# FitzHugh-Nagumo attention kernel: tanh ahead of the squares, squares in f16, cubes by halves

## The chip, the cores and the metric

The kernel runs on the 8 cores of one Trainium2 chip, one sequence of the batch on each core, with no exchange between them. The time is in device microseconds and is that of the slowest core. Engines are named as the profile names them: PE multiplies matrices (PEld is its weight load), ACT evaluates functions, DVE and POOL work element by element, SP issues DMAs.

## The reference

Per sequence, 128 time steps of 256 oscillators are integrated by Runge-Kutta steps, and the trace of `q` goes through an attention block with a residual; its sum with the input goes through a second small attention and a gated feed-forward layer. The change touches the first part only:

```python
def _derivative(q, p, drive, coupling, bias):
    i_couple = jnp.tanh(q) @ coupling.T
    dq = q - q ** 3 / 3.0 - p + drive + i_couple + bias
    dp = EPSILON * (q + ALPHA - BETA * p)
    return (dq, dp)
...
def scan_fn(carry, drive):
    q, p = carry
    q, p = _rk4_step(q, p, drive, coupling, bias)   # DT = 0.01, four derivatives
    return ((q, p), q)
(_, _), q_trace_tbn = jax.lax.scan(scan_fn, (q0, p0), drive_tbn)   # 128 steps
```

## The kernel before

The kernel does not walk through the 128 steps. It starts from a guess of the whole trajectory and improves it in three **sweeps** (`SWEEPS = 3`, r = 0, 1, 2), followed by one finer correction. A tile holds 128 oscillators as partitions and time along the row (128 or 129 elements); the 256 oscillators are two such halves, c = 0 and c = 1. `qc[r]` is the trajectory that sweep r starts from; `qc[0]` and `qc[1]` are f16, `qc[2]` is f32.

One sweep is a ring around four engines, and the lines are those of the program text and the profile:

- ACT (L613 to L638): for each half a square `csq` (L616) and a `tanh` `cth` (L618), then for both halves together the growth factors `cgrow` (L620, exp of `cprod`); in sweeps 0 and 1 a copy `qt`. Sweep 0 is followed by preparations that sweep 1 waits behind in ACT's queue: `still`, `c_neg`, `c_fine`, `c_third`, three `gam` copies, `alpha` (L610 to L635).
- DVE (L710 to L762): `cprod` (L711), the product of neighbouring points; the cubes `ccub` = `csq` times `qc` (L714), one instruction for both halves; `cadd` (L756), which takes the sum out of PSUM; and two scans (L761), one for each half, that solve the linear recurrence and give `qc[r+1]`. In sweep 0 the coupling matrix is cast to f16 (`c_16`, printed as `c`, L729) between the cubes and `d_hi`.
- PE (L861 to L893): into one PSUM bank, the product with `m1`, the drive `d_hi`, four 128-column products of the coupling matrix with `cth` per half (L833), and last the cubes, added by an identity (`diag`, L829) in two 256-column products. `cps_done` after the last one releases `cadd`. Weight folds (L267), which do not depend on the sweeps, stand between sweeps 1 and 2 and ahead of the `cth` products of sweep 2.

Each engine runs its instructions in the order of the program, and semaphores counted in that order connect them: `csq_done` and `cth_done` count halves, `ccub_done` counts sweeps. Nothing schedules at run time. Behind the last scan come the finer correction, the attention and the feed-forward layer, where PE, DVE and ACT wait for each other in turn, and the write of the result. Four checks of the trajectory follow; if one is not met, a plain step-by-step loop does the work again.

Of the kernel before, what the change touches and what calls it, by code (L numbers as in the profile page):

```python
# [6 lines left out]
P = 128  # L7
B, T, N = 8, 128, 256
NC = N // P
# [45 lines left out]
UNIT = 256.0  # L55
# [25 lines left out]
ALU = mybir.AluOpType  # L81
# [8 lines left out]
def fhn_attention_ffn(nc, x_feat, x_tok, small_in, cond_row, coupling_t, wq_t, wk_t, wv_t,  # L90
                      wo, wq2_t, wk2_t, wo2, w_gate_up_t, w_down_t, out):
    with ExitStack() as ctx:
        def sb(name, shape, dt=F32):
            return ctx.enter_context(nc.sbuf_tensor(name, shape, dt))
# [57 lines left out]
        qc = [sb(f"qc{r}", [P, NC, T + 2] if r < 2 else [P, NC, T + 1], F16 if r < 2 else F32) for r in range(SWEEPS + 1)]  # L152
        q_end = qc[SWEEPS]
        qt = sb("qt", [P, 2, N], F16)
        csq = sb("csq", [P, 2, NC, T + 1])
        cth = sb("cth", [P, SWEEPS, NC, T + 2], F16)
        ccub = sb("ccub", [P, 2, NC, T + 1], F16)
        cprod = sb("cprod", [P, 2, NC, T])
        cgrow = sb("cgrow", [P, 2, NC, T])
        cadd = sb("cadd", [P, 2, NC, T])  # L160
# [435 lines left out]
        @block.scalar  # L596
        def _(act):
            nc.scalar.preload_act_table_set("exp_and_others")  # L598
            act.wait_ge(s["cond_in"], 16)
            nc.scalar.activation(decay[:, :], cf[:, :], ACT.Square, scale=GUESS_DECAY ** 0.5).then_inc(s["decay_done"], 1)  # L600
            act.wait_ge(s["decay_done"], 1)
            act.wait_ge(s["t_done"], 1)
            for c in range(NC):
                nc.scalar.activation(guess[:, c, :], minus_t[:, :], ACT.Exp, scale=decay[:, c:c + 1]).then_inc(s["guess_done"], 1)

            def weighed_rows():
                act.wait_ge(s["np_done"], 1)
                act.wait_ge(s["rate_done"], 3)
                for c in range(NC):
                    nc.scalar.activation(still[:, c, :], np_row[:, 0:T], ACT.Identity, bias=bias_e[:, c:c + 1],  # L610
                                         scale=v_rate[:, c:c + 1]).then_inc(s["still_done"], 1)

            for r in range(SWEEPS):  # L613
                for c in range(NC):
                    act.wait_ge(s["cq_done"], NC * r + c + 1)
                    nc.scalar.activation(csq[:, r % 2, c, :], qc[r][:, c, 0:T + 1], ACT.Square,  # L616
                                         scale=(DT / 6.0) ** 0.5 / UNIT).then_inc(s["csq_done"], 1)
                    nc.scalar.activation(cth[:, r, c, 0:T + 1], qc[r][:, c, 0:T + 1], ACT.Tanh, scale=1.0 / UNIT).then_inc(s["cth_done"], 1)  # L618
                act.wait_ge(s["cprod_done"], r + 1)
                nc.scalar.activation(cgrow[:, r % 2, :, :], cprod[:, r % 2, :, :], ACT.Exp, bias=step_bias[:, :],  # L620
                                     scale=-DT / (UNIT * UNIT)).then_inc(s["cgrow_done"], 1)
                if r < 2:
                    act.wait_ge(s["qt_psum"], r + 1)
                    nc.scalar.activation(qt[:, r, :], psum[:, 3, 0:N], ACT.Copy, scale=1.0 / UNIT).then_inc(s["qt_done"], 1)
                if r == 0:
                    weighed_rows()
                    act.wait_ge(s["ct_in"], 16)
                    act.wait_ge(s["c_16_done"], 1)
                    nc.scalar.activation(c_neg[:, :, :], c_16[:, :, :], ACT.Copy, scale=-1.0).then_inc(s["c_neg_done"], 1)
                    nc.scalar.activation(c_fine[:, :, :], ct[:, :, :], ACT.Copy, scale=HALF_H * UNIT).then_inc(s["c_fine_done"], 1)  # L630
                    nc.scalar.activation(c_third[:, :, :], c_16[:, :, :], ACT.Copy, scale=1.0 / 3.0).then_inc(s["c_third_done"], 1)
                    for to, times in ((gam_u, 1.0 / UNIT), (gam_u_neg, -1.0 / UNIT), (gam_neg, -1.0)):
                        nc.scalar.activation(to[:, :], gam[:, :], ACT.Copy, scale=times).then_inc(s["gammas"], 1)
                    for c in range(NC):
                        nc.scalar.activation(alpha[:, c, :], np_row[:, 0:T], ACT.Copy, scale=a_rate[:, c:c + 1]).then_inc(s["alpha_done"], 1)  # L635
                if r == 1:
                    act.wait_ge(s["at_mid_done"], 2)
                    nc.scalar.activation(mc[:, :], at_mid[:, :], ACT.Copy, scale=-W_RATE * BETA).then_inc(s["mc_done"], 1)  # L638
            nc.scalar.activation(open_at[:, :, :], cprod[:, (SWEEPS - 1) % 2, :, :], ACT.Identity, bias=ones[:, 0:1],
                                 scale=-1.0 / (UNIT * UNIT)).then_inc(s["open_at_done"], 1)  # L640
            act.wait_ge(s["gap_done"], 1)
            nc.scalar.activation(bent_d[:, :, :], gap[:, :, :], ACT.Square, scale=EDGE ** -0.5).then_inc(s["bent_done"], 1)
            act.wait_ge(s["cth_done"], NC * SWEEPS)
            nc.scalar.activation(th_sq[:, :, :], cth[:, SWEEPS - 1, :, 0:T], ACT.Square, scale=GAP ** -0.5).then_inc(s["th_sq_done"], 1)
            act.wait_ge(s["th_sq_done"], 1)
            nc.scalar.activation(edge[:, :, :], th_sq[:, :, :], ACT.Identity, bias=edge_bias[:, :]).then_inc(s["edge_done"], 1)

            for c in range(NC):
                act.wait_ge(s["cq_done"], NC * SWEEPS + c + 1)
                nc.scalar.activation(th[:, c, :], q_end[:, c, :], ACT.Tanh, scale=1.0 / UNIT).then_inc(s["th_done"], 1)  # L650
                nc.scalar.activation(sq[:, c, :], q_end[:, c, :], ACT.Square, scale=1.0 / UNIT).then_inc(s["sq_done"], 1)
            act.wait_ge(s["q_tok_psum"], 1)
            nc.scalar.activation(q_tok[:, :], psum[:, 3, 0:N], ACT.Copy, scale=-SUM_P / 3.0 * HALF_H).then_inc(s["q_tok_done"], 1)
            fold_out(act, 2, wqk[:, :, :].rearrange("p c n -> p (c n)"), psum[:, 7, :])
            act.wait_ge(s["both_sq_done"], 1)
            nc.scalar.activation(grow[:, :, :], both_sq[:, :, :], ACT.Exp, bias=step_bias[:, :], scale=-HALF_H).then_inc(s["grow_done"], 1)
            nc.scalar.preload_act_table_set("natural_log_exp_and_others")
            for c in range(NC):
                act.wait_ge(s["dq0_done"], c + 1)
                nc.scalar.activation(dq_sq[:, c, :], dq0[:, c, 0:T], ACT.Square,  # L660
                                     scale=(2.0 ** 10 * UNIT / 2.0 * DT) ** 0.5 / UNIT / UNIT ** 0.5).then_inc(s["dq_sq_done"], 1)
            act.wait_ge(s["dqt_psum"], 1)
            nc.scalar.activation(dqt[:, :], psum[:, 3, 0:N], ACT.Copy, scale=-1.0 / UNIT).then_inc(s["dqt_done"], 1)
            scaled_q(act, tail)
            fold_out(act, 3, wvo[:, 0, :], psum[:, 1, 0:N])
            nc.scalar.activation(beta_part[:, :], psum[:, 1, 0:N], ACT.Copy, scale=bet[:, 0:1]).then_inc(beta_out, 1)
            tail_act(act, tail)
            act.wait_ge(s["dq1_done"], NC)
            act.wait_ge(s["dq_turn_done"], 1)
            checks = ((dq1[:, :, 1:T + 1], 1.0 / (SETTLED * UNIT)), (dq_turn[:, :, :], 1.0 / (TURNED * UNIT)),  # L670
                      (sq[:, :, :], 1.0 / INSIDE ** 2), (swing[:, :, :], DT / (CURVED * UNIT ** 3)))
            for i, (of, scale) in enumerate(checks):
                nc.scalar.activation(ok_sq[:, i, :, 0:of.shape[-1]], of, ACT.Square, scale=scale,
                                     accum_out=ok_sum[:, i:i + 1]).then_inc(s["ok_sums"], 1)

        @block.vector
        def _(dve):
# [33 lines left out]
                nc.vector.tensor_tensor(cprod[:, r % 2, :, :], qc[r][:, :, 0:T], qc[r][:, :, 1:T + 1], ALU.mult).then_inc(s["cprod_done"], 1)  # L711

            def cubed(r):
                nc.vector.tensor_tensor(ccub[:, r % 2, :, :], csq[:, r % 2, :, :], qc[r][:, :, 0:T + 1], ALU.mult).then_inc(s["ccub_done"], 1)  # L714

            squared(0)
            nc.vector.tensor_scalar(v_rate[:, :], cf[:, :], -DRIVE * SUM_P / 6.0 * (1.0 - TO_Q), DRIVE * SUM_P / 6.0 * P_SHIFT, ALU.mult,
# [5 lines left out]
            nc.vector.tensor_tensor(at_both[:, 0:T], at_n[:, 0:T], at_n[:, 1:T + 1], ALU.add).then_inc(s["at_n_done"], 1)  # L723
            dve.wait_ge(s["at_n_done"], 2)
            nc.vector.tensor_scalar(m1[:, :], at_both[:, 0:T], -COUPLE, None, ALU.mult).then_inc(s["m1_done"], 1)
            dve.wait_ge(s["csq_done"], NC)
            cubed(0)
            dve.wait_ge(s["ct_in"], 16)
            nc.vector.tensor_scalar(c_16[:, :, :], ct[:, :, :], COUPLE, None, ALU.mult).then_inc(s["c_16_done"], 1)  # L729
# [3 lines left out]
            for r in range(SWEEPS):  # L733
                if r:
                    squared(r)
                    dve.wait_ge(s["csq_done"], NC * (r + 1))
                    cubed(r)
                if r == 0:
                    dve.wait_ge(s["at_n_done"], 1)
# [87 lines left out]
        def _(pe):  # L827
# [28 lines left out]
            for r in range(SWEEPS):  # L856
# [23 lines left out]
                if r == 0:  # L880
                    pe.wait_ge(s["d_hi_done"], 1)
                    add(to, PLUS, d_hi[:, :, :])
                pe.wait_ge(s["ccub_done"], r + 1)
                add(to, PLUS, ccub[:, to, :, 0:T])
                add(to, PLUS, ccub[:, to, :, 1:T + 1], stop=True).then_inc(s["cps_done"], 1)
                if r == 0:
                    keep_warm(2, WARM[2])
                    pe.wait_ge(s["consts"], 2)
# [233 lines left out]
```

## Time and profile before

| | before |
|---|---|
| median of 3 runs | 47.17 us (47.09 to 47.38) |
| profiled execution, whole | 47.12 us |
| its span, slowest core | 45.2 us (cores 45.0 to 45.2) |
| busy: PE, DVE, ACT, POOL | 85%, 64%, 60%, 15% of the span |
| chain that ended last: PE, ACT, DVE, issue, DMA | 50%, 17%, 17%, 6%, 5% |
| granted PE clock | full (1.000) on all cores and in all 40 slices |

The profile is of one execution. The difference of 1.9 us between its span and its whole time lies before the first and behind the last instruction. In the rows further down, a timeline row begins with the start in us and the time from the first start to the last end of the instructions merged into it ("x4"); "idle before" and its releaser stand in brackets. Instructions of DVE and ACT overlap at their ends, so that two in a row can start less than their duration apart.

### The profile page before, as it was taken

The page shows a single profiled execution, that of the slowest core. Times are in us where ns is not written, and L with a number is a line of the kernel's source. Part 1 is how long each engine was busy: PE and PEld are TensorE (multiplying, and loading weights), DVE is VectorE, ACT ScalarE, POOL GpSimd, SP SyncE. Part 2 cuts the span into 40 slices and gives each one's busy share as a digit, 9 for nine tenths or more (in the row PEclk, how much of TensorE's full clock was granted, in tenths as well). Part 3 has the DMA queues.
Part 4 walks back from the last instruction along what each step waited for, and adds up shares of the span by engine and source line. Part 5 has one row for each costly group of instructions (what it writes and reads, how often), then busy time and mean ns, then how long its engine had stood idle before and what let it go on. Part 6 is the DMA issues. An engine that isn't in the chain of part 4 may idle for free.

```text
span 45.1 us, 901 instructions; the slowest of 8 cores (45.0 to 45.2 us)
## 1 busy us (share of the span) xinstructions
PE 38.3 (85%) x289; PEld 27.1 (60%) x289; DVE 28.9 (64%) x110; ACT 27.0 (60%) x84; POOL 6.7 (15%) x24
## 2 busy tenths in 40 slices
PE   0999959669999999998999998799699899699710
PEld 0342346348888999577789554387157558588300
DVE  2997979998979999969952764941820004920250
ACT  3738999994799579994034661331589434991000
POOL 4689930000000000000000080420000000000000
PEclk9999999999999999999999999999999999999999
DMA  0049999998998999776100000000000000000002
GB/s 0 7 53 242 291 242 298 279 169 99 236 248 305 305 363 341 254 320 283 65 0 0 0 0 0 0 0 0 0 0 0 0 15 0 0 0 0 0 23 94
DMA packets 1908, 5.11 MB, mean 113 GB/s; under 512 B 352, under 2 KB 1008, under 8 KB 1648
## 3 DMA queue, kind: packets, MB, share of 16 engines
q1 hardware_dynamic: 1904, 5.06, 40.9%
q8 instruction: 2, 0.03, 0.3%
q14 instruction: 2, 0.02, 0.1%
HBM read 4.93 MB, written 0.13 MB: 112 GB/s over the span
## 4 chain that ended last, share of the span: by engine, by line
PE 50%; ACT 17%; DVE 17%; issue 6%; DMA 5%; DVEq 0%; ACTq 0%
PE psum L397 8%; PE psum L267 6%; DMA small<-in_small_in 5%; PE psum L833 5%; PE psum L366 4%; PE psum L293 3%; PE psum L350 2%; PE psum L829 2%; ACT still L610 2%; PE psum L343 2%; PE psum L312 2%; PE psum L279 2%; ACT csq L616 2%; PE psum L374 2%; PE psum L330 2%
## 5 line engine op out<-in xcount | busy, mean ns | idle before, releaser
L264 PE MATMUL psum<-warm 128*128 128x512 f16 x21 | 7.8, 480 | 1.1 <-DVE warm L678 1.1
L264 PEld LDWEIGHTS psum<-warm 128*128 128x128 f16 x21 | 2.5, 127 | 3.2 <-issue 1.8
L397 PE MATMUL psum<-w_dn,hid 128*128 128x256 f32 x16 | 3.7, 384 | 0.4 <-DVE hid L532 0.4
L540 POOL TENSOR_TENSOR resid<-xt,qtok 128x256 f32<-128x256 f32 x1 | 0.9, 945 | 20.0 <-DVE nmax L487 20.0
L397 PEld LDWEIGHTS psum<-w_dn,hid 128*128 128x128 f32 x16 | 3.0, 190 | 1.0 <-issue 0.6
L833 PE MATMUL psum<-cth,c 128*128 128x128 f16 x28 | 2.7, 220 | 0.7 <-ACT cth L618 0.4
L833 PEld LDWEIGHTS psum<-cth,c 128*128 128x128 f16 x28 | 1.8, 97 | 1.5 <-DVE c L729 0.5
L761 DVE TENSOR_TENSOR_SCAN qc<-cgrow,cond_u,cadd 128x128 f32<-128x128 f32 (+1 forms) x6 | 2.6, 474 | 0.1
L616 ACT ACTIVATE csq<-qc 128x129 f32<-128x129 f16 (+1 forms) x6 | 1.8, 300 | 1.1 <-DVE qc L761 0.9
L535 DVE TENSOR_TENSOR y<-psum,x 128x256 f32<-128x256 f32 x1 | 0.4, 425 | 2.9 <-PE psum L397 2.9
L267 PE MATMUL psum<-wo_sb,wvt 128*128 128x256 f32 x8 | 2.2, 380 | 0.0
L366 PE MATMUL psum<-w_gu,head 128*32 128x256 f32 x32 | 1.9, 381 | 0.2 <-DVE head L522 0.2
L267 PE MATMUL psum<-wkt,wqt 128*128 128x256 f32 x8 | 2.1, 380 | 0.0
L455 ACT ACTIVATE sg<-psum 128x256 f32<-128x256 f32 x4 | 1.3, 381 | 1.1 <-PE psum L374 1.1
L511 DVE CUSTOM_DVE_ANT_0 sm<-psum,km 128x256 f32<-128x256 f32 x2 | 0.8, 420 | 1.6 <-PE psum L338 1.6
L444 ACT ACTIVATE ex<-sm,nmax 128x256 f32<-128x256 f32 x2 | 1.0, 508 | 1.4 <-DVE nmax L515 1.4
L532 DVE TENSOR_TENSOR hid<-sg,psum 128x256 f32<-128x256 f32 x4 | 1.4, 416 | 0.7 <-ACT sg L455 0.7
L528 DVE COPY weighed<-psum 128x256 f32<-128x256 f32 x1 | 0.4, 425 | 2.1 <-PE psum L366 2.1
L578 POOL TENSOR_SCALAR diag<-ident 128x128 f16<-128x128 f32 x5 | 1.7, 354 | 0.3
L618 ACT ACTIVATE cth<-qc 128x129 f16<-128x129 f16 (+1 forms) x6 | 1.8, 296 | 0.0
L417 ACT ACTIVATE z<-psum 128x129 f32<-128x129 f32 x1 | 0.3, 281 | 2.5 <-PE psum L293 2.5
L598 ACT ACT_TABLE_LOAD x1 | 1.3, 1283 | 0.7 <-PEq L1114 0.7
(245 smaller groups left out, 106.6 us busy)
## 6 DMA issues: line engine op xcount, KB each, us to landing
w_gu<-in_w_gate_up_t SPq DMA_DIRECT2D x1, 2048.0 KB, 14.2
w_dn<-in_w_down_t SPq DMA_DIRECT2D x1, 1024.0 KB, 16.2
ct<-in_coupling_t SPq DMA_DIRECT2D x1, 256.0 KB, 4.1
wqt<-in_wq_t SPq DMA_DIRECT2D x1, 256.0 KB, 4.3
wkt<-in_wk_t SPq DMA_DIRECT2D x1, 256.0 KB, 5.6
wvt<-in_wv_t SPq DMA_DIRECT2D x1, 256.0 KB, 5.5
wo_sb<-in_wo SPq DMA_DIRECT2D x1, 256.0 KB, 6.4
xf<-in_x_feat SPq DMA_DIRECT2D x1, 128.0 KB, 4.9
```

The lines of the kernel that those rows point to most:

```text
L264: mm(psum[:, to, :], warm_16[:, :], warm_16[:, None, :].to_broadcast([P, BANK // P, P]), start=True, stop=True)
L267: return mm(psum[:, to, m * N:(m + 1) * N], left[:, k, m * P:(m + 1) * P], right[:, k, :], start=(k == 0), stop=(k == NC - 1))
L293: last = mm(psum[:, (0, 4)[m], 0:T + 1], wqk[:, k, m * P:(m + 1) * P], xhat[:, k, :], start=(k == 0), stop=(k == NC - 1))
L366: last = mm(psum[i * TILE:(i + 1) * TILE, WEIGHED_BANK[half], 0:HALF], head[:, k, :], w_gu[:, k, at:at + HALF], start=(k == 0), stop=(k == ...
L397: last = mm(psum[:, Y_BANK, 0:N], hid[:, at, :], w_dn[:, at, :], start=(n == 0 and j == 0), stop=(n == len(GATED_OF) - 1 and j == HALF // ...
L455: nc.scalar.activation(sg[:, at:at + HALF], psum[:, SPREAD_BANK[half][i], 0:HALF], ACT.Silu).then_inc(s["silu_done"], 1)
L532: nc.vector.tensor_tensor(hid_flat[:, at:at + HALF], sg[:, at:at + HALF], psum[:, SPREAD_BANK[half][TILES // 2 + i], 0:HALF], ALU.mult).th ...
L578: nc.gpsimd.tensor_scalar(diag[:, i, :], ident[:, 0:P], times, 0.0, ALU.mult, ALU.add).then_inc(s["diags"], 1)
L616: nc.scalar.activation(csq[:, r % 2, c, :], qc[r][:, c, 0:T + 1], ACT.Square, scale=(DT / 6.0) ** 0.5 / UNIT).then_inc(s["csq_done"], 1)
L618: nc.scalar.activation(cth[:, r, c, 0:T + 1], qc[r][:, c, 0:T + 1], ACT.Tanh, scale=1.0 / UNIT).then_inc(s["cth_done"], 1)
L761: scan(qc[r + 1][:, c, 1:T + 1], cgrow[:, r % 2, c, :], cadd[:, r % 2, c, :], cond_u[:, c:c + 1], ALU.mult, ALU.add).then_inc(s["cq_done"], 1)
L833: last = mm(psum[:, to, m * P:(m + 1) * P], part[:, k, m * P:(m + 1) * P], moving, start=start and m == 0, stop=stop and m == NC - 1)
```

## The change

Three things in the sweeps, all of them three times (r = 0, 1, 2): ACT's `tanh` of a half stands ahead of its square; the squares are written in f16 (with rows padded to 130 elements); the cubes are made by one DVE instruction for each half, which waits for that half's square, and PE adds them in four 128-column products, two per half, where it had two of 256 columns for both halves. `ccub_done` counts halves.

```diff
-        csq = sb("csq", [P, 2, NC, T + 1])
+        csq = sb("csq", [P, 2, NC, T + 2], F16)
         cth = sb("cth", [P, SWEEPS, NC, T + 2], F16)
-        ccub = sb("ccub", [P, 2, NC, T + 1], F16)
+        ccub = sb("ccub", [P, 2, NC, T + 2], F16)
...
                     act.wait_ge(s["cq_done"], NC * r + c + 1)
-                    nc.scalar.activation(csq[:, r % 2, c, :], qc[r][:, c, 0:T + 1], ACT.Square,
+                    nc.scalar.activation(cth[:, r, c, 0:T + 1], qc[r][:, c, 0:T + 1], ACT.Tanh, scale=1.0 / UNIT).then_inc(s["cth_done"], 1)
+                    nc.scalar.activation(csq[:, r % 2, c, 0:T + 1], qc[r][:, c, 0:T + 1], ACT.Square,
                                          scale=(DT / 6.0) ** 0.5 / UNIT).then_inc(s["csq_done"], 1)
-                    nc.scalar.activation(cth[:, r, c, 0:T + 1], qc[r][:, c, 0:T + 1], ACT.Tanh, scale=1.0 / UNIT).then_inc(s["cth_done"], 1)
...
             def cubed(r):
-                nc.vector.tensor_tensor(ccub[:, r % 2, :, :], csq[:, r % 2, :, :], qc[r][:, :, 0:T + 1], ALU.mult).then_inc(s["ccub_done"], 1)
+                for c in range(NC):
+                    dve.wait_ge(s["csq_done"], NC * r + c + 1)
+                    nc.vector.tensor_tensor(ccub[:, r % 2, c, 0:T + 1], csq[:, r % 2, c, 0:T + 1], qc[r][:, c, 0:T + 1],
+                                            ALU.mult).then_inc(s["ccub_done"], 1)
...
-                pe.wait_ge(s["ccub_done"], r + 1)
-                add(to, PLUS, ccub[:, to, :, 0:T])
-                add(to, PLUS, ccub[:, to, :, 1:T + 1], stop=True).then_inc(s["cps_done"], 1)
+                for c in range(NC):
+                    pe.wait_ge(s["ccub_done"], NC * r + c + 1)
+                    for at in range(2):
+                        last = mm(psum[:, to, c * P:(c + 1) * P], diag[:, PLUS, :], ccub[:, to, c, at:T + at], start=False,
+                                  stop=(c == NC - 1 and at == 1))
+                last.then_inc(s["cps_done"], 1)
```

The two waits for all of `csq` that stood ahead of `cubed(0)` and `cubed(r)` are gone with it.

On ACT, in sweep 1, before; `alpha` is the last of the preparations behind sweep 0, `qc` is `qc[1]`:

```order
L635 ACTIVATE alpha<-np_row,a_rate 128x128 x2
L616 ACTIVATE csq<-qc 128x129 [waits cq_done]
L618 ACTIVATE cth<-qc 128x129
L616 ACTIVATE csq<-qc 128x129 [waits cq_done]
L618 ACTIVATE cth<-qc 128x129
L620 ACTIVATE cgrow<-cprod,step_bias 128x256 [waits cprod_done]
```

The same place in the change:

```order
L635 ACTIVATE alpha<-np_row,a_rate 128x128 x2
L616 ACTIVATE cth<-qc 128x129 [waits cq_done]
L617 ACTIVATE csq<-qc 128x129
L616 ACTIVATE cth<-qc 128x129 [waits cq_done]
L617 ACTIVATE csq<-qc 128x129
L620 ACTIVATE cgrow<-cprod,step_bias 128x256 [waits cprod_done]
```

The `tanh` of half 1 moves from fourth to third place and the square of half 1 from third to fourth; `cgrow` stays behind all four.

On PE, the end of sweep 1 and the fold behind it, before (`psum<-cth,c` are the coupling products of half 1):

```order
L833 MATMUL psum<-cth,c 128x128 [waits cth_done]
L833 MATMUL psum<-cth,c 128x128 x3
L829 MATMUL psum<-ccub,diag 128x256 [waits ccub_done]
L829 MATMUL psum<-ccub,diag 128x256
L267 MATMUL psum<-wkt,wqt 128x256 [waits qk_in]
```

The same place in the change:

```order
L834 MATMUL psum<-cth,c 128x128 [waits cth_done]
L834 MATMUL psum<-cth,c 128x128 x3
L887 MATMUL psum<-ccub,diag 128x128 [waits ccub_done]
L887 MATMUL psum<-ccub,diag 128x128
L887 MATMUL psum<-ccub,diag 128x128 [waits ccub_done]
L887 MATMUL psum<-ccub,diag 128x128
L267 MATMUL psum<-wkt,wqt 128x256 [waits qk_in]
```

The wait for the cubes is split: the first pair needs half 0 only, and the second pair alone stands behind half 1.

## Rows read from the trace of the kernel before

**Rows 1.** The page's first line, the span.

```profile
span 45.1 us, 901 instructions; the slowest of 8 cores (45.0 to 45.2 us)
```

**Rows 2.** Chain that ended last, in order of time: start us, us, what.

```profile
8.49 0.58 ACT alpha L635 x2
...
9.28 0.21 ACT cth L618
...
13.11 0.33 PE psum L829 x3
...
14.30 0.46 DVE qc L761
```

**Rows 3.** Timeline, sweep 0 and the preparations behind it, DVE, ACT and PE.

```profile
5.55 0.49 DVE L725 TENSOR_SCALAR m<-at_both 128x128 f16<-128x128 f32 x1
5.69 0.42 DVE L714 TENSOR_TENSOR ccub<-csq,qc 128x258 f16<-128x258 f32 x1
5.71 0.87 ACT L610 ACTIVATE still<-np_row,bias_e,v_rate 128x128 f32<-128x128 f32 x2
6.03 0.42 DVE L729 TENSOR_SCALAR c<-ct 128x512 f16<-128x512 f32 x1
6.54 0.63 ACT L629 ACTIVATE c_neg<-c 128x512 f16<-128x512 f16 x1
8.91 0.23 PE L872 MATMUL psum<-diag,qc 128*128 128x128 f16 x1 [0.36 <-DVE qc L761]
```

**Rows 4.** Timeline, sweep 1, ACT, DVE and PE.

```profile
8.98 0.29 ACT L616 ACTIVATE csq<-qc 128x129 f32<-128x129 f16 x1
9.18 0.30 ACT L618 ACTIVATE cth<-qc 128x129 f16<-128x129 f16 x1
9.38 0.29 ACT L616 ACTIVATE csq<-qc 128x129 f32<-128x129 f16 x1
9.58 0.30 ACT L618 ACTIVATE cth<-qc 128x129 f16<-128x129 f16 x1
9.71 0.43 DVE L714 TENSOR_TENSOR ccub<-csq,qc 128x258 f16<-128x258 f32 x1
9.94 0.40 PE L833 MATMUL psum<-cth,c 128*128 128x128 f16 x4
10.19 0.39 PE L829 MATMUL psum<-ccub,diag 128*128 128x256 f16 x2
10.69 0.42 DVE L756 SCALAR_TENSOR_TENSOR cadd<-cgrow,psum 128x256 f32<-128x256 f32 x1 [0.15 <-PE psum L829]
```

**Rows 5.** Timeline, sweep 2, ACT, DVE and PE (PE's products in two pieces).

```profile
11.67 0.31 ACT L616 ACTIVATE csq<-qc 128x129 f32<-128x129 f32 x1 [0.93 <-DVE qc L761]
12.09 0.30 ACT L616 ACTIVATE csq<-qc 128x129 f32<-128x129 f32 x1
12.29 0.30 ACT L618 ACTIVATE cth<-qc 128x129 f16<-128x129 f32 x1
12.37 0.39 PE L833 MATMUL psum<-cth,c 128*128 128x128 f16 x4
12.51 0.51 ACT L620 ACTIVATE cgrow<-cprod,step_bias 128x256 f32<-128x256 f32 x1
12.73 0.39 PE L833 MATMUL psum<-cth,c 128*128 128x128 f16 x4
12.95 0.38 PE L829 MATMUL psum<-ccub,diag 128*128 128x256 f16 x2
13.44 0.42 DVE L756 SCALAR_TENSOR_TENSOR cadd<-cgrow,psum 128x256 f32<-128x256 f32 x1 [0.26 <-PE psum L829]
```

**Rows 6.** Groups of DVE by shape: busy us, mean ns | idle before.

```profile
L714 DVE TENSOR_TENSOR ccub<-csq,qc 128x258 f16<-128x258 f32 x3 | 1.3, 426 | 0.0
...
L766 DVE TENSOR_TENSOR th_sum<-th 128x128 f32<-128x128 f32 x2 | 0.5, 284 | 0.0
...
L781 DVE TENSOR_TENSOR open_w<-open_at,wh 128x256 f16<-128x256 f16 x1 | 0.3, 284 | 0.0
```

More of the change, by code:

```diff
@@ L725, in _ @@
             nc.vector.tensor_scalar(m1[:, :], at_both[:, 0:T], -COUPLE, None, ALU.mult).then_inc(s["m1_done"], 1)
-            dve.wait_ge(s["csq_done"], NC)
             cubed(0)
@@ L735, in _ @@
                     squared(r)
-                    dve.wait_ge(s["csq_done"], NC * (r + 1))
                     cubed(r)
```

## Prediction

> **What bounds the kernel now.** I read the span first [rows 1], then the chain that ended last, in order of time [rows 2], then the timeline of each sweep. The chain shows that the sweeps stand on it: it goes through ACT's preparations (alpha, 8.49), the square and tanh of half 0 of sweep 1 (9.28), PE's products and cube additions, and from 14.30 through the scans of sweep 2 on DVE. A stall that goes in a sweep therefore shortens the whole, if no second engine arrives at the same time. To see that, ask in each sweep what `cadd`, its end, waits for: 0.15 us for PE in sweep 1 [rows 4] and 0.26 us in sweep 2 [rows 5]. DVE idles there, and PE's last cube addition comes last.
>
> What does that addition wait for? In sweep 1 two things at once. The tanh of half 1 is ACT's fourth instruction (9.58 to 9.88), the four products follow at 9.94, 0.06 later, and end their issue at 10.19. The cubes, which had to wait for the square of half 1 (9.38 to 9.67), run from 9.71 to 10.14, and with 0.05 for the semaphore that is 10.19 too [rows 4]. To move one alone would gain nothing. In sweep 2 the products of half 1 start at 12.73, 0.14 after the tanh's end at 12.59, and the additions follow at 12.95 [rows 5].
>
> **The change, step by step.** I use the times of the profiled execution, 47.12 us in all (the runs shown have the median 47.17). What a half of the cubes costs on DVE is the price that no row shows. Rows bound it: two f32 inputs of 128 elements take 284 ns, f16 inputs of 256 elements take 284 ns, and f32 ones of 258 take 426 [rows 6]. From the f32 rows an element costs (426 - 284) / 130 = 1.1 ns over a fixed 145 ns; from the f16 row it is (284 - 145) / 256 = 0.54 ns. So 129 f16 elements take 145 + 70 = 0.22 us if f16 keeps its faster rate at an odd length, and 0.285 us if not. I take 0.22 in sweeps 0 and 1, where all three tiles are f16, and 0.285 in sweep 2, where `qc[2]` is f32. Two instructions in a row start their duration less 0.08 apart (5.69 to 6.03 for a 0.42 one [rows 3]), here 0.14 or 0.20.
>
> *Sweep 0.* Here the cubes are not waited for by PE in time; what matters is the cast `c_16` behind them in DVE's queue, since ACT's `c_neg` waits for it and everything up to `alpha` and sweep 1 is queued behind `c_neg`. The cast starts 0.34 after the cubes, ends at 6.45, and `c_neg` starts at 6.54, 0.09 later [rows 3]. Two halves in place of one whole hold DVE for 2 x 0.14 = 0.28, so the cast comes 0.06 earlier. ACT is free after the two `still`, 2 x 0.39 after 5.71, at 6.49 [rows 3]; there `c_neg` starts. Gain 0.05, passed on through the queue to the first instruction of sweep 1, from 8.98 to 8.93. Its data are there: PE takes the same half of `qc` at 8.91 [rows 3].
>
> *Sweep 1* (times before that shift). ACT's four instructions start 0.20 apart and last 0.30 [rows 4]; their cost does not change (square 0.29, tanh 0.30, whichever type is written). The tanh of half 1 becomes third and ends at 9.68; its products are issued from 9.74 to 9.99. The square of half 1 becomes fourth and ends at 9.88; DVE follows 0.03 later, as before (9.67 to 9.71), at 9.91. The half's cubes are ready at 9.91 + 0.22 = 10.13, PE sees them at 10.18. Half 0's additions have been issued by then, from 9.99. Left are two 128-column products: one step of 0.06 and one duration of 0.22 (four take 0.40 and are 0.06 apart [rows 4]), so PE ends at 10.46. Before, it ended at 10.19 + 0.39 = 10.58. Gain 0.12; with 0.285 for the half, 0.06. What is late next: the square of half 1 and its cubes, by 0.19 over the products.
>
> *Sweep 2.* The first four products start at 12.37 because PE comes from the folds then, not because of the tanh, and they take 4 x 0.06 to 12.60. The tanh of half 1 now ends at 12.09 + 0.30 = 12.39, so half 1's products follow at once, half 0's additions at 12.84, and half 1's could start at 12.95. The square of half 1 ends at 12.59; its cubes run from 12.62 to 12.91 and PE sees them at 12.96, the same moment. End 12.96 + 0.28 = 13.24, before 12.95 + 0.38 = 13.33 [rows 5]. Gain 0.09. `cgrow`, the other thing `cadd` waits for, ends at 13.02 as before and stays hidden; `gap`, behind the cubes on DVE, comes 0.07 later and is covered by the 0.26 in which DVE waits for PE.
>
> *The four products.* Moving 4 x 128 columns is the same work as 2 x 256: two wide ones take 0.39 from the first start to the last end, four narrow ones 0.40 [rows 4]. I cost them at nothing; without that cover it would be 0.01 in a sweep.
>
> A rule of the Trainium skill speaks against this edit: "TensorE: Matmul & The Clock Gate", section "Back-to-back issue gap", puts a sustained stream of weight load and 128-column product at about 81 ns each. By that the two products left behind half 1 would cost 0.02 more in each of sweeps 1 and 2, and the sum would be 46.90. This case's trace does not agree so far: eight products of that shape are 0.06 apart [rows 4, 5].
>
> Sum: 0.05 + 0.12 + 0.09 = 0.26 us; 47.12 - 0.26 = **46.86 us**, about 0.6% below the median. Behind the sweeps the chain goes on through the scans [rows 2], and nothing there has a start of its own that I can find, so the gain stays.
>
> Bounds of the unknown price: at 0.285 for every half sweep 0 turns into a loss (2 x 0.20 = 0.40 for 0.34, 0.06 late), and the sum is -0.06 + 0.06 + 0.09 = 0.09 gained, 47.03 us. At the other end, if a half cost only about the fixed 145 ns, sweep 1 would gain 0.07 more and sweep 2, held by PE's own queue at 12.95, 0.01 more: 46.78.
>
> **Rivals.**
>
> *The halves run at the f32 rate* (odd length or a row start that breaks it): 47.03, as just worked out. For it speaks that no row shows an odd f16 length; against it, that the f16 instruction in the trace is clearly faster than f32 ones of its size.
>
> *Slower: sweep 0 pays for the second instruction.* POOL works at the same time there, and DVE's instructions are erratic: `m1` with 128 elements took 0.49, more than the cubes with 258 [rows 3]. If each half holds DVE as long as the whole did, 0.34, the cast comes 0.34 later, `c_neg` starts at 6.88, and ACT's queue carries all of it into sweep 1, 8.98 to 9.32, far behind its data. With the other sweeps' 0.21 gained, that is 47.12 + 0.34 - 0.21 = 47.25. It decides from a cast that is 0.21 late, that is 0.55 for both halves. Against it: the cast follows the cubes at the usual 0.34 even there, so `m1` delayed itself and not the queue.
>
> The Trainium skill has the rule for it, in "VectorE: DVE Perf Modes", section "The TRN2 errata — SBUF-src ops pay a fixed extra latency per instruction": many small tiles pay per tile what a large one pays once. The rows agree with a fixed part, about 0.145 us, but it is already in the 0.22 above.
>
> *PE's queue gives part back.* PE comes to sweep 2 from the folds, and I let these move up by the whole 0.12 of sweep 1. If they start behind the last addition as late as before, up to that much is missing when PE reaches sweep 2, where it has nothing to spare (12.95 against 12.96). Then sweep 2 gains nothing, and the sum is 0.17 less what is missing over 0.09: 0.14, or 46.98. For it: the fold's weights are float32 and were loaded under an addition that is now half as wide. Against it: half a width is only 0.06 of the 0.12.
>
> *More:* a half near its fixed cost, 46.78.
>
> **How the numbers follow.** Forecast (46.80 to 46.93) 0.55; f32 rate 0.13; part given back by PE's queue 0.15; slower in sweep 0 0.07; more 0.08; and 0.02 that rounding the squares to f16 turns one of the four checks, which would start the step-by-step loop and cost many times the whole. The range runs from 46.70, the low bound of the price less 0.08 by which the runs shown lie below their median, to 47.15, past the f32 rate and the part given back and short of the slower rival. A measurement of this kernel can tell about 1% from no change, 0.47 us. The forecast's 0.6% lies within; faster by over 1% (below 46.70) needs more than the low bound: 0.06. Slower by over 1% needs the slower rival doubled or the checks: 0.03. Within 1%: 0.91.
>
> **What the profile after would show.** Cubes as two DVE instructions of about 0.22 us in sweeps 0 and 1 and 0.285 in sweep 2; `c_neg` without a gap behind `still`; in sweep 1 the products of half 1 0.06 behind a tanh that comes third, and `cadd` 0.12 closer to the sweep's first ACT instruction (1.71 before); in sweep 2 this distance 1.77 less 0.09. PE's second pair of additions should wait for the cubes in sweep 1 and meet them in sweep 2. I am wrong if the halves are not shorter than 0.285, if `cadd` turns out to wait for `cgrow`, or if the time between the last scan and the end grows.

## The result, and the profile after

| | before | after |
|---|---|---|
| median, us (lowest to highest) | 47.13 (46.99 to 47.38) | 47.84 (47.51 to 48.39) |
| ratio | 1 | 1.0113, 95% interval 1.0065 to 1.0162 |
| profiled execution, us | 47.12 | 47.51 |
| spans of its cores, us | 45.0 to 45.2 | 45.3 to 45.4 |
| TensorE products (page) | 289 | 295 |

By the ratio the change made the kernel 1.1% slower, about 0.5 us (0.3 to 0.8 by the interval), where 0.6% faster was forecast; the range ended at 47.15. Ratios, intervals and the times outside the spans further down leave out slow executions, of which after had one (48.39 us; its median without it is 47.77), while the medians count them. From here on VectorE is the profile's DVE, TensorE its PE and ScalarE its ACT. Two things stand in the table. Even the core that ends first takes 0.3 us more. And that is not all: 47.51 less the slowest span, 45.4, leaves 2.1 us outside, where before there were 1.9.

First the sweeps, by the timeline of core 5, the slowest (start us, us, engine, line, operation; in brackets the idle time before it). Sweep 1, which answers to [rows 4]:

```profile
8.88 0.30 ACT L616 ACTIVATE cth<-qc 128x129 f16<-128x129 f16 x1
9.28 0.30 ACT L616 ACTIVATE cth<-qc 128x129 f16<-128x129 f16 x1
9.48 0.30 ACT L617 ACTIVATE csq<-qc 128x129 f16<-128x129 f16 x1
9.55 0.48 DVE L716 TENSOR_TENSOR ccub<-csq,qc 128x129 f16<-128x129 f16 x2
9.63 0.40 PE L834 MATMUL psum<-cth,c 128*128 128x128 f16 x4
9.87 0.52 PE L887 MATMUL psum<-ccub,diag 128*128 128x128 f16 x4
10.49 0.42 DVE L757 SCALAR_TENSOR_TENSOR cadd<-cgrow,psum 128x256 f32<-128x256 f32 x1
```

The tanh of half 1 comes third (9.28), its products follow at 9.63, the second cubes end at 10.03, the last addition at 10.39, and `cadd` starts 10.49 - 8.88 = 1.61 after the sweep's first instruction, 1.71 before. Sweep 1 works as drawn. Sweep 2, which answers to [rows 5]:

```profile
11.47 0.32 ACT L616 ACTIVATE cth<-qc 128x129 f16<-128x129 f32 x1 [0.82 <-DVE qc L762]
12.19 0.53 DVE L716 TENSOR_TENSOR ccub<-csq,qc 128x129 f16<-128x129 f16 x2
12.22 0.61 PE L834 MATMUL psum<-cth,c 128*128 128x128 f16 x8
12.68 0.39 PE L887 MATMUL psum<-ccub,diag 128*128 128x128 f16 x4
13.59 0.42 DVE L757 SCALAR_TENSOR_TENSOR cadd<-cgrow,psum 128x256 f32<-128x256 f32 x1 [0.55 <-PE psum L887]
```

PE's last cube addition ends at 12.68 + 0.39 = 13.07. `cadd` waits for that and starts at 13.59, half a microsecond later. The row's bracket still puts the idle time down to PE. The chain of waits of the same core, in order of time (start us, us, what; "issue" is time in which the engine waits for nothing that the profile shows, DVEq is VectorE's queue), says otherwise:

```profile
12.84 0.24 PE psum L887 x4
13.08 0.03 issue
13.11 0.02 DVEq L756
13.13 0.46 issue
13.59 0.43 DVE cadd L757
```

The wait ahead of `cadd` (L756) is over at 13.13. Then VectorE starts nothing for 0.46 us. All eight cores have this pause, 0.46 to 0.47 by their records; in sweep 1, and in sweeps 1 and 2 of the kernel before, `cadd` follows its wait by 0.045 (in sweep 0 by 0.03 to 0.09). From the start of the third `cadd` to the start of the last addition, `y`, every kernel of this study takes 29.21 to 29.24 us. So nothing gives the pause back.

Sweep 0 differs from core to core. On core 5, where the input `small`, which `still` needs by way of `v_rate`, comes late, the rows that answer to [rows 3] are:

```profile
5.65 0.87 ACT L610 ACTIVATE still<-np_row,bias_e,v_rate 128x128 f32<-128x128 f32 x2
5.65 0.36 DVE L716 TENSOR_TENSOR ccub<-csq,qc 128x129 f16<-128x129 f16 x2
5.92 0.42 DVE L731 TENSOR_SCALAR c<-ct 128x512 f16<-128x512 f32 x1
6.44 0.63 ACT L629 ACTIVATE c_neg<-c 128x512 f16<-128x512 f16 x1
```

`c_neg` follows the two `still` without a gap. On core 0, where `small` comes early and `still` starts at 5.28, it does not. Here is core 0 after, and then core 0 before:

```profile
5.22 0.57 DVE L716 TENSOR_TENSOR ccub<-csq,qc 128x129 f16<-128x129 f16 x2
5.71 0.57 DVE L731 TENSOR_SCALAR c<-ct 128x512 f16<-128x512 f32 x1
6.37 0.63 ACT L629 ACTIVATE c_neg<-c 128x512 f16<-128x512 f16 x1 [0.22 <-DVE c L731]
```

```profile
5.22 0.52 DVE L714 TENSOR_TENSOR ccub<-csq,qc 128x258 f16<-128x258 f32 x1
5.66 0.51 DVE L729 TENSOR_SCALAR c<-ct 128x512 f16<-128x512 f32 x1
6.26 0.63 ACT L629 ACTIVATE c_neg<-c 128x512 f16<-128x512 f16 x1
```

Two halves hold VectorE for 0.49 there, one whole did for 0.44, and the cast takes 0.06 longer, so `c_neg` comes 0.11 late.

### The profile page after: what moved, and what is told of

It reads as the page before. It is cut to its first block, busy times and chain, and to the rows that moved or that the text cites. A ratio compares the mean times of both kernels' runs of the same rounds, so it can differ in the third digit from the quotient of the medians.

```text
span 45.3 us, 916 instructions; the slowest of 8 cores (45.3 to 45.4 us)
## 1 busy us (share of the span) xinstructions
PE 38.2 (84%) x295; PEld 27.1 (60%) x295; DVE 28.9 (64%) x113; ACT 27.1 (60%) x84; POOL 6.7 (15%) x24
## 4 chain that ended last, share of the span: by engine, by line
PE 49%; DVE 17%; ACT 17%; issue 8%; DMA 5%; DVEq 0%; ACTq 0%
PE psum L397 8%; PE psum L267 6%; DMA small<-in_small_in 5%; PE psum L366 4%; PE psum L834 4%; PE psum L293 2%; PE psum L350 2%; PE psum L343 2%; ACT still L610 2%; ACT cth L616 2%; PE psum L312 2%; PE psum L279 2%; PE psum L374 2%; PE psum L330 2%; PE psum L320 1%
## 5 line engine op out<-in xcount | busy, mean ns | idle before, releaser
L617 ACT ACTIVATE csq<-qc 128x129 f16<-128x129 f16 (+1 forms) x6 | 1.8, 297 | 0.0
```

The costliest lines, as they stand in the source:

```text
L617: nc.scalar.activation(csq[:, r % 2, c, 0:T + 1], qc[r][:, c, 0:T + 1], ACT.Square, scale=(DT / 6.0) ** 0.5 / UNIT).then_inc(s["csq_done"], 1)
```

## The experiments

Theory A: VectorE pauses for 0.46 us at a fixed place of its instruction stream, whatever stands there. Counting each of its records in the trace from 0, waits too where they have a record of their own, the third `cadd` is number 56 before and 59 after. Its rival: the pause comes with the change itself.

**One idle instruction more.** After, plus a one-column memset near the start of VectorE's stream:

```diff
+            nc.vector.memset(filler[:, 0:1], 0.0).then_inc(s["rows_done"], 1)
             dve.wait_ge(s["rows_done"], 12)
```

> The changed kernel with one memset of a single column more on DVE, among the memsets at the start, where DVE later waits anyway. In the changed kernel the cubes of sweep 2 were added by 13.07 us and DVE's wait for that passed at 13.11, but the third cadd started only at 13.59, 0.46 after its wait with nothing left to wait for, on all eight cores. Theory A (DVE's instruction stream has a pause of about 0.46 us at a fixed count of instructions, and the three instructions that the change adds moved it from behind the scans' dispatch to the third cadd): with one more instruction the pause falls in front of cadd's wait, where DVE idles anyway. The gap of 0.46 goes, the span falls by 0.4 from 45.3 to about 44.9, the time to about 46.9, 0.5% under the kernel before. Theory B (the pause belongs to the change itself: to the sum that is released by a half-wide addition, or to the f16 cubes): nothing moves, gap 0.46, span 45.3, time as the changed kernel, 1% above before.

Measured: 47.27 (kernel before beside it 47.23), ratio 1.0021 [0.9993, 1.0050]. `cadd` is number 60 and the pause is gone. Timeline and chain of core 2 (the chain now stays on PE and no longer goes through `cadd`):

```profile
11.40 0.32 ACT L617 ACTIVATE cth<-qc 128x129 f16<-128x129 f32 x1 [0.82 <-DVE qc L765]
13.11 0.42 DVE L760 SCALAR_TENSOR_TENSOR cadd<-cgrow,psum 128x256 f32<-128x256 f32 x1
```

```profile
12.78 0.23 PE psum L890 x4
13.00 0.11 PE psum L833
13.11 0.45 PE psum L837 x8
```

Sweep 2 now takes 13.11 - 11.40 = 1.71. By the ratios an instruction more made the kernel 0.4 us faster than after. But the spans, 44.8 to 45.0, are 0.2 below those before, and the time is not: something is left.

**Three idle instructions more in the kernel before.**

```diff
+            for i in range(3):
+                nc.vector.memset(filler[:, i:i + 1], 0.0).then_inc(s["rows_done"], 1)
```

> The kernel before with three memsets of a single column more on DVE at the start, and nothing else. Theory A (pause at a fixed count of DVE's instructions): the third cadd gets it, starts 0.4 later after its wait than the 0.07 of before, and the span grows by about 0.4 to 45.5, the time to about 47.5. Theory B (the pause belongs to the change): three memsets in idle time, time as before, 47.1.

Measured: 47.74, 1.0119 [1.0071, 1.0166]: about the loss of the change, with none of its edits, but made up otherwise. Sweep 2 takes 2.19 in place of 1.77, the whole pause, and outside the spans lie 1.87 us, as before. `cadd` is number 59. Chain of core 5:

```profile
13.34 0.02 DVEq L758
13.36 0.46 issue
13.82 0.43 DVE cadd L759
```

So the pause needs neither the halves nor any other part of the change; three instructions more ahead of `cadd` are enough.

**Waits in place of an instruction.** After, with two waits on events long past at the start of VectorE's stream; they left one record more.

```diff
             dve.wait_ge(s["rows_done"], 12)
+            dve.wait_ge(s["head_zeroed"], 1)
+            dve.wait_ge(s["warm_done"], 1)
```

> The changed kernel with two waits more, on events long past, ahead of the first scan at the start of VectorE's queue, and no computing instruction more. If the place of the pause is counted over all of VectorE's instructions, waits among them: the third cadd moves past place 59 and starts within 0.1 us after its wait, distance of sweep 2 near 1.71. If only computing instructions count: the pause stays in front of cadd, 0.46 us, distance near 2.12. Time 47.1 to 47.3 in the first case, 47.5 to 47.8 in the second.

Measured: one time, 47.41; `cadd` is number 60, sweep 2 takes 1.71, no pause. Waits count too, where they leave a record.

**The parts alone.** Only the order of tanh and square:

```diff
-                    nc.scalar.activation(csq..., ACT.Square, ...)
                     nc.scalar.activation(cth..., ACT.Tanh, ...)
+                    nc.scalar.activation(csq..., ACT.Square, ...)
```

> The kernel before with the tanh of a half ahead of its square, and nothing else. By the working of the prediction the products of sweep 1 end their issue 0.20 earlier but the whole cubes wait for a square that is 0.20 later: sweep 1 loses 0.20, sweep 2 0.15, so about 47.5. Rival: the cubes had room and it is a gain of 0.1 to 0.2.

Measured: 47.56, 1.0063 [1.0025, 1.0100]; distances 1.91 and 1.93 (1.71 and 1.77 before). Without the halves, the earlier tanh makes the whole cubes late. Only the type of the squares:

```diff
-        csq = sb("csq", [P, 2, NC, T + 1])
+        csq = sb("csq", [P, 2, NC, T + 1], F16)
```

> The kernel before with the squares in f16, and nothing else. Cubes of 258 f16 elements at about 0.28 in place of 0.43 in sweeps 0 and 1; sweep 1 gains nothing, as the products end at the same moment, sweep 0 about 0.05 through the cast and c_neg. About 47.1, the same as before. If the cubes alone were the limit of sweep 1, 0.1 less.

Measured: 47.20, 0.9994 [0.9964, 1.0025]; distances 1.68 and 1.77, `c_neg` at 6.12 on an early core. Timeline of core 1, DVE and ACT:

```profile
9.29 0.30 DVE L714 TENSOR_TENSOR ccub<-csq,qc 128x258 f16<-128x258 f16 x1
11.96 0.43 DVE L714 TENSOR_TENSOR ccub<-csq,qc 128x258 f16<-128x258 f16 x1
6.12 0.63 ACT L629 ACTIVATE c_neg<-c 128x512 f16<-128x512 f16 x1
```

The whole takes 0.30 where `qc` is f16 and 0.43 in sweep 2, where it is f32. For sweep 0, one whole in f16 is the better half of the change: 0.14 earlier than before on an early core, where halves were 0.11 late.

**Sweep 0 whole again, without and with two idle instructions.**

```diff
+                if r == 0:
+                    dve.wait_ge(s["csq_done"], NC)
+                    nc.vector.tensor_tensor(ccub[:, 0, :, 0:T + 1], csq[...], qc[0][...], ALU.mult).then_inc(s["ccub_done"], NC)
+                    return
```

> The change, but with sweep 0's cubes made by one f16 instruction; sweeps 1 and 2 by halves with the tanh first. Theory A (a pause of about 0.46 us before the record of VectorE at place 59, counted from the first, whatever that instruction is): the third cadd moves to place 58 and starts about 0.05 after its wait; place 59 is now the first scan behind it, which waits for cadd anyway, so the pause lies under cadd's 0.42 and the scan comes at most 0.1 late. The sweeps then give what the parts gave so far: c_neg 0.10 to 0.14 earlier than in the kernel before, sweep 1 from its first ScalarE instruction to cadd 1.61 us, sweep 2 about 1.71; the span near 44.7 and the time 46.9 (47.05 if the part outside the span stays 0.15 longer, as in the run with one instruction more). Rival (the pause belongs to cubes made by halves in sweep 2, and the one more instruction of the earlier run only moved something else): cadd of sweep 2 is again about 0.46 late, distance near 2.1, time 47.4 or more.

Measured: 47.63, 1.0097 [1.0059, 1.0134]. The placing was wrong: the wait of this instruction became a record of its own, so `cadd` was number 59 once more, and the pause stood in front of it again. Chain of core 1:

```profile
12.79 0.02 DVEq L761
12.82 0.46 issue
13.28 0.43 DVE cadd L762
```

> The same kernel with two one-column memsets more at the start of VectorE's queue, so that the third cadd stands at place 60 and the pause falls into the wait ahead of it. Theory A: cadd 0.05 to 0.07 after its wait, distance of sweep 2 near 1.71, and the scans without a delay; the time equals that of the kernel without the two memsets or is up to 0.1 lower, 46.85 to 47.0. If the part outside the span grows with VectorE's instruction count, it is about 0.1 above instead.

Measured: 47.37, 1.0024 [0.9982, 1.0066], where 46.85 to 47.1 was expected. `cadd` is number 61, no pause, `c_neg` at 6.12, distances 1.61 and 1.71, five of the eight cores at 44.6. The early cores before had 45.0, and still the whole was no faster. Place 59 is now not the wait, as expected, but `gap`, and it does not pause: it starts 0.08 before the cubes in front of it end. Timeline of core 0:

```profile
12.53 0.52 DVE L724 TENSOR_TENSOR ccub<-csq,qc 128x129 f16<-128x129 f16 x2
12.97 0.42 DVE L762 TENSOR_TENSOR gap<-qc 128x256 f32<-128x256 f32 x1
```

**The kernel before once more**, for scale, no edit:

> The kernel before once more under another name, as a measure of what two equal kernels differ by here. Both theories: ratio 1.000 within 0.005, time 47.1 to 47.3, median span of the cores 45.0, distances 1.71 and 1.77.

Measured: 47.23, 1.0009 [0.9974, 1.0044]; distances 1.71 and 1.77.

**What lies outside the spans.** For each execution take its time less the span of its slowest core. For after, the two kernels with idle instructions in it (47.27 and 47.37), the one with waits and the one with sweep 0 whole, the median of this lies between 2.11 and 2.17; for the kernel before and its variants so far between 1.81 and 1.87. What the first have in common is the four products: TensorE has six products more. Theory C says that these 0.3 us come with TensorE's longer program. The four products alone, cubes whole:

```diff
-                add(to, PLUS, ccub[:, to, :, 0:T])
-                add(to, PLUS, ccub[:, to, :, 1:T + 1], stop=True).then_inc(s["cps_done"], 1)
+                for c in range(NC):
+                    for at in range(2):
+                        last = mm(psum[:, to, c * P:(c + 1) * P], diag[:, PLUS, :], ccub[:, to, c, at:T + at], ...)
+                last.then_inc(s["cps_done"], 1)
```

> The kernel before with one part of the change alone: the cubes are made whole and in f16 from f32 squares as before, but added in four products of 128 columns instead of two of 256, six products more in all. So far the kernels that have the four products took 2.11 to 2.17 us outside the slowest core's span, those without 1.81 to 1.87. Theory C (those 0.3 us belong to TensorE's longer program): spans as before within 0.05, distances 1.71 and 1.77 (0.01 more at most), about 2.15 outside the span, time 47.4, ratio 1.005 to 1.007. Rival D (they belong to the halves on VectorE, or to chance): time 47.1 to 47.2, ratio within 0.002 of 1.

Measured: 47.85, 1.0129 [1.0076, 1.0182], more than expected. Distances 1.72 and 1.78 and 2.13 outside, as theory C has it. The other 0.3 lies in single cores: in the profiled execution core 1 has 45.6 and the others 44.9 to 45.2. Why a straggler came so often in these six executions stays open.

**Four products more, then two.** Halves in sweeps 1 and 2 only, with two idle VectorE instructions; then in sweep 1 only, without them:

```diff
+        HALVES = (1, 2)
...
+                if r not in HALVES:
+                    pe.wait_ge(s["ccub_done"], made + 1)
+                    add(to, PLUS, ccub[:, to, :, 0:T])
+                    last = add(to, PLUS, ccub[:, to, :, 1:T + 1], stop=True)
```

> Sweep 0 as in the kernel before but in f16 (square first, cubes whole, two products of 256 columns); sweeps 1 and 2 as changed; two one-column memsets more at the start of VectorE's queue, so that the third cadd lies past place 59. TensorE has four products more than before. Spans: c_neg 0.10 to 0.14 earlier, distances 1.61 and 1.71, so 0.3 below before, most cores near 44.65. Theory C with a cost per product: 0.2 outside the span, time 47.0 to 47.1. Theory C with a cost that comes whole past some length of the program: 47.2 to 47.3 if it is reached. Rival D by chance: 46.85 to 46.9.

> f16 squares and cubes everywhere; sweeps 0 and 2 otherwise as in the kernel before (square first, whole cubes, two wide products); sweep 1 alone as changed. No filler: the third cadd lies at place 57, ahead of the pause. TensorE has two products more than before. Distances 1.61 and 1.77, c_neg 0.10 to 0.14 earlier, most cores near 44.75, 0.2 below before. Theory C: outside the span 1.85 if two products cost nothing there (time 46.9 to 47.0), 1.95 if each costs 0.05 (47.0 to 47.05), 2.15 if it comes whole (47.2). Rival D by chance: 46.9 to 47.0.

Measured: 47.00, 0.9970 [0.9941, 1.0000], and 46.98, 0.9975 [0.9945, 1.0006]. Outside the spans 1.79 and 1.90. Neither four nor two products bring the 0.3 us. `cadd` stands at 60 and 57, both without a pause; sweep 2 takes 1.71 and 1.77. In the second the 0.06 of sweep 2 is missing, and two products fewer bring nothing for it.

**Products that compute nothing.** Six of 8 columns in the kernel before, where TensorE waits near its end; then two in the version with halves in sweeps 1 and 2:

```diff
+            for _ in range(6):
+                mm(psum[:, 3, 8:16], warm_16[:, :], warm_16[:, 0:8], start=True, stop=True)
             pe.wait_ge(s["ok_done"], 2)
```

> The kernel before with six TensorE products of 8 columns more, near the end of TensorE's program where it waits 0.92 us for the checks; nothing reads them. Theory C (0.3 us outside the span come with six more TensorE instruction pairs, whatever they compute): spans as before within 0.05, about 2.13 outside the slowest core's span in place of 1.83, time 47.4, ratio 1.005 to 1.008. Rival E (the cost belongs to the four products themselves, to the cubes added by halves): as before, 47.1, ratio within 0.002 of 1.

> The version with halves in sweeps 1 and 2 (47.00) and two such idle 8-column products more on TensorE, so six more than before in all instead of four. Theory C as a step between four and six: spans unchanged (44.6 to 44.7 on most cores), 2.13 outside, time 47.3. Rival E: 47.0, as without them.

Measured: 47.40, 1.0053 [1.0027, 1.0079], and 47.32, 1.0038 [1.0010, 1.0065]; outside the spans 2.16 both times. In the first the six lie in idle time, by core 0's timeline of TensorE, and its span is 44.9 (45.0 before):

```profile
42.19 0.29 PE L959 MATMUL psum<-warm 128*128 128x8 f16 x6
43.28 0.19 PE L961 MATMUL psum<-ones,ok_all 128*1 128x1 f32 x2 [0.79 <-DVE ok_all L822]
```

So the cost goes with the number of TensorE's instructions, not with what the products do: two idle ones turned 47.00 into 47.32.

**Both costs taken out of the change.** One idle VectorE instruction, and in sweep 0 two wide products in place of four; the cubes of sweep 0 stay in halves.

```diff
+                if r == 0:
+                    pe.wait_ge(s["ccub_done"], NC)
+                    add(to, PLUS, ccub[:, to, :, 0:T])
+                    last = add(to, PLUS, ccub[:, to, :, 1:T + 1], stop=True)
```

> The changed kernel with both suspected costs taken away and nothing else undone: one one-column memset more at the start of VectorE's queue (the third cadd moves past place 59), and sweep 0's cubes, still made in two halves, added by two wide products (four TensorE products more than before, not six). Theory A with C: distances 1.61 and 1.71, sweep 0 as in the changed kernel (c_neg 6.37 on the early cores), most cores 44.9, 1.83 outside, time 47.0. Rival E: 47.25, as with the memset alone.

Measured: 47.03, 0.9964 [0.9929, 0.9999]; 1.85 outside; distances 1.61 and 1.71. Core 3:

```profile
8.80 0.30 ACT L617 ACTIVATE cth<-qc 128x129 f16<-128x129 f16 x1
10.41 0.42 DVE L760 SCALAR_TENSOR_TENSOR cadd<-cgrow,psum 128x256 f32<-128x256 f32 x1
11.39 0.32 ACT L617 ACTIVATE cth<-qc 128x129 f16<-128x129 f32 x1 [0.83 <-DVE qc L765]
13.10 0.42 DVE L760 SCALAR_TENSOR_TENSOR cadd<-cgrow,psum 128x256 f32<-128x256 f32 x1
```

The pages' first count of engines (busy us, share, instructions) shows where the step lies. After, the same with both costs gone, and the version with two idle products:

```profile
PE 38.2 (84%) x295; PEld 27.1 (60%) x295; DVE 28.9 (64%) x113; ACT 27.1 (60%) x84; POOL 6.7 (15%) x24
```

```profile
PE 38.0 (84%) x293; PEld 27.0 (60%) x293; DVE 29.0 (64%) x114; ACT 27.2 (60%) x84; POOL 6.7 (15%) x24
```

```profile
PE 38.3 (85%) x295; PEld 27.4 (61%) x295; DVE 28.8 (64%) x114; ACT 27.2 (60%) x84; POOL 7.0 (15%) x24
```

All eight kernels with 295 products, 63 executions: 2.16 us outside the slowest span (2.06 to 2.28). All seven others, with 289 to 293, 66 executions: 1.85 (1.71 to 2.06). The step is 0.31 us and lies between 293 and 295 products. The total over all engines does not make it: four kernels have 913 instructions by their pages, and the two with 295 products take 2.13 and 2.16 us outside, the two with 293 take 1.79 and 1.85.

## Why the prediction was wrong, step by step

*Sweep 1, gain 0.12.* Right: 0.10. The half took 0.23 for 0.22; an odd f16 length keeps its rate, so the rival of the f32 rate falls.

*Sweep 2, gain 0.09.* PE's part was right for the most: from the first ACT instruction to the last addition 13.07 - 11.47 = 1.60, against 13.33 - 11.67 = 1.66 before, 0.06 of the 0.09. Without the pause `cadd` comes after 1.71, a gain of 0.06. The half took 0.29 to 0.30, near the 0.285. The step that failed is the last one, that `cadd` starts right behind what it waits for. With three VectorE instructions more in front of it, it came 0.46 after its wait in place of 0.045, and sweep 2 lost 0.35 where it should have gained 0.09. The prediction priced the halves by how long they hold VectorE and gave the stream they stand in no price.

*The four products, cost nothing.* In the sweeps this was right: the distances with the four products alone are 0.01 longer. The eight products of sweep 2 take 0.61, so (0.61 - 0.22) / 7 = 0.056 apart. The Trainium skill's 81 ns ("TensorE: Matmul & The Clock Gate", section "Back-to-back issue gap") does not hold in these rows, and nothing of the loss is due to it. Outside the sweeps it was wrong: the sum was made against a span and a fixed 1.9 around it, and six products more raised what lies around it by 0.31.

*Sweep 0, gain 0.05.* Right on late cores (`c_neg` 0.79 after `still` for 0.83 before, 0.04), wrong in sign on early ones (0.11 late). The rival that sweep 0 pays for the second instruction had the place right: the cast came late, while POOL worked, but by 0.05 and slower by 0.06, not by 0.34. The fixed part that the Trainium skill's "VectorE: DVE Perf Modes" states, in the section "The TRN2 errata — SBUF-src ops pay a fixed extra latency per instruction", is in the rows: two halves of 0.23 against one whole of 0.30 make 0.16 for an instruction (an estimate from these rows), about the 0.145 of the prediction.

*PE's queue gives part back.* Hardly: the products of sweep 2 start 0.75 after its first ACT instruction (12.22 - 11.47), against 0.70 before (12.37 - 11.67), and the eight then run without a break. That is at most the 0.03 by which sweep 2 fell short, not its 0.09.

*The sum.* For a core with an early `small`: 0.11 lost in sweep 0, 0.10 and 0.06 gained, 0.42 for the pause, together 0.37 lost; core 0 went from 45.0 to 45.3. With 0.31 outside it is 0.68. A late core gains 0.04 in sweep 0, so it loses 0.22 in its span and 0.53 in all. Measured are 0.53 (0.31 to 0.76) by the ratio and 0.64 from the 47.77 of after. Take both costs out and 47.03 is left against 47.20 beside it, a gain of 0.17 where 0.26 was forecast. Sweeps 1 and 2 account for 0.05 of the difference; sweep 0, with its loss on early cores, is still in it, and the remaining 0.04 is less than the interval of that ratio, 0.16 to either side, can tell.

Of the chances, the 0.91 for within 1% rested on the terms alone. A cost that depends on where instructions stand had no rival at all.

## What to carry to other kernels

Instructions have a price besides the time they hold their engine: before splitting one, look at what will then stand behind a wait, and after it read the chain for an "issue" piece behind a wait that is already over. Add an idle instruction or two and run again: where a pause comes or goes with them, it hangs on where the instructions stand and not on what the edit does. And compare the time with the spans in every execution; a loss that no core shows lies around the program.

## What was not expected of the hardware

Where the third `cadd` is record 59 of VectorE's stream, it starts 0.462 to 0.467 us after its wait, on all eight cores of three kernels. The other twelve, before among them, have it at 56, 57, 60 or 61, and it follows its wait by 0.044 to 0.045. That the pause stands at place 59 whatever is there, as theory A has it, is not shown. In the five kernels with 60, place 59 is the wait ahead of `cadd`, which could hide it. But with 61 it is `gap`, which starts without a pause, and in the six with 56 or 57 it is a wait whose record begins 0.06 to 0.11 us after the record in front of it began. What is shown is that one to three instructions or waits more ahead of `cadd` bring the pause or take it away. No instruction transfer lies near the pause in the records: the first inside the span starts after 17 us in these three kernels. What the sequencer does in it was not seen.

From 295 TensorE products on, 0.31 us are added outside every core's span. Of what lies there the records have only instruction transfers: three behind the span's end on every core, the first 0.5 to 0.8 us and the end of the last 1.7 to 2.3 us behind it, before and after alike. They do not show where the 0.31 us go. The Trainium skill's "Runtime: NRT & Kernel Launch", section "Instruction fetch mechanics", tells that a taken branch to code outside the loaded window has to fetch it first; whether the end of this program, which branches over a loop, pays that way was not tried.

The versions with halves in sweeps 1 and 2 (47.00), in sweep 1 alone (46.98), and the change without its two costs (47.03) are each about 0.3% faster than before, at the edge of what these runs can tell; none stands out.
